# A two-layer graph network on one core: the second layer's output made block by block, a shorter last edge chunk, biases as a 97th row

### What is the reference?

```python
# N = 6250 nodes, E = 200000 edges sorted by dst, 96 features, all float32
def L0(x, src, dst, edge_attr, W_edge, b_edge, eps, W1, b1, W2, b2):
    ea = edge_attr @ W_edge.T + b_edge
    aggr = segment_sum(relu(x[src] + ea), dst, N)
    h = relu(((1 + eps) * x + aggr) @ W1.T + b1)
    return h @ W2.T + b2

def L1(feat, src, dst, W, b):
    m = relu(feat[src]) + 1e-7
    a = exp(m) / segment_sum(exp(m), dst, N)[dst]     # (shifted by the segment's maximum)
    return (feat + segment_sum(a * m, dst, N)) @ W + b

h = relu(layernorm(x));  x = x + L0(h, ...)
h = relu(layernorm(x));  x = x + L1(h, ...)
```

### Which lines change?

Three things change. In the second layer each block's transposed quotient is added to the features in a small tile `node_t`, multiplied by the weights two blocks behind the block matmuls (`finish`), added to the residual rows of that block (`add_final`), and stored at once; for this the residual is written to memory after layer one and read back block by block on ScalarE's DMA queue. In the first layer the last chunk gathers and sums its three tiles that hold edges instead of eight, and its count matmuls are put ahead of the wait for its rows. Both dense layers' biases become a 97th row of their weights against a row of ones (set by GpSimd memsets and one VectorE memset); the two VectorE adds of the biases to the residual go, as does a memset that the block matmuls, now over 125 partitions instead of 128, no longer need.

```diff
+T_END = -(-E // P) % T
...
-assert NB % BU == 1
+FIRST = 2
+LAST = FIRST + (NB - FIRST) // BU * BU
...
-        w2s = sb("w2s", [D, D])
-        wgs = sb("wgs", [D, D])
+        w2s = sb("w2s", [D + 1, D])
+        wgs = sb("wgs", [D + 1, D])
         b1c = sb("b1c", [D, 1])
         epsc = sb("epsc", [D, 1])
         epsp = sb("epsp", [D, 1])
-        b2c = sb("b2c", [NP, D])
-        bgc = sb("bgc", [NP, D])
+        final = sb("final", [P, BU, D])
+        node_t = sb("node_t", [P, 2, P])
...
-        uT = acc[:, 1, 0:N]
-
-        h1t = zone[0:D, 0:NB * P]
+        uT = planes[0:D + 1, NW:NW + N]
+
+        h1t = zone[0:D + 1, 0:NB * P]
...
-            for buf, b in ((b2c, b2), (bgc, bg)):
-                sp.dma_start(buf[:, :], b.to_broadcast([NP, D])).then_inc(w_in, 16)
-            for buf, w in ((wet[0:D, :], w_edge_t), (w1s[:, :], w1_t), (w2s[:, :], w2_t), (wgs[:, :], wg),
-                           (b1c[:, :], b1)):
+            for buf, w in ((wet[0:D, :], w_edge_t), (w1s[:, :], w1_t), (w2s[0:D, :], w2_t), (w2s[D:D + 1, :], b2),
+                           (wgs[0:D, :], wg), (wgs[D:D + 1, :], bg), (b1c[:, :], b1)):
...
+                sp.wait_ge(node_out, NG)
+                sp.dma_start(residual.rearrange("(p j) d -> p j d", j=NJ), xs[:, :, :]).then_inc(residual_out, 16)
...
+                sp.wait_ge(node_out, 2 * NG)
+                sp.dma_start(out.rearrange("(p j) d -> p j d", j=NJ), xs[:, :, :]).then_inc(out_done, 16)
+                sp.wait_ge(out_done, 16)
             sp.end_ifs()
-            sp.wait_ge(node_out, 2 * NG)
-            sp.dma_start(out.rearrange("(p j) d -> p j d", j=NJ), xs[:, :, :]).then_inc(out_done, 16)
-            sp.wait_ge(out_done, 16)
...
+            chunk_rows(NC // IS, NC % IS - 1, T_END)
+
+            pool.wait_ge(layer_summed, 1)
+            nc.gpsimd.memset(planes[D:P, NW:NW + N], 1.0).then_inc(ones_ready, 1)
+            nc.gpsimd.memset(zone[D:P, NS * CE:NB * P], 1.0).then_inc(ones_ready, 1)
...
+                pe.wait_ge(ones_ready, 2)
...
+            def last_chunk(c, u):
+                values = load(pe, flat_meta, c * MW, SC + GC + 2,
+                              [(CB - 1) * 512] * SC + [NPAIR] * GC + [MAXWIN, NC * MAXWIN])
+                pe.wait_ge(row_done, c + 1)
+                for g in range(GC):
+                    count_steps(c, u, g, values[g * GS:(g + 1) * GS], values[SC + g])
+                pe.wait_ge(msg_done, c + 1)
+                pe.wait_ge(onehot_done, c + 1)
+                pe.wait_ge(acc_done, c + 1)
+                for t in range(T_END):
+                    last = nc.tensor.matmul(sum_ps[u % 2][:, 0:WIN], msg[:, u % 2, t, :], onehot[:, u % 2, t, :],
+                                            start=(t == 0), stop=(t == T_END - 1))
+                last.then_inc(sum_done, 1)
+                more_sums(0, u, values[SC + GC], values[SC + GC + 1])
...
+                    chunk(i, u)
+            for u in range(NS - 1):
+                chunk(NC // NS - 1, u)
+            last_chunk(NC - 1, NS - 1)
...
-                            ps[:, u % 2, 0:4 * D], blocks[u % 3].rearrange("p (d j) -> p j d", j=NJ)[:, j, :],
-                            table16[:, j, :], start=(j == 0), stop=(j == NJ - 1))
+                            ps[:, u % 2, 0:4 * D], blocks[u % 3][0:NP].rearrange("p (d j) -> p j d", j=NJ)[:, j, :],
+                            table16[0:NP, j, :], start=(j == 0), stop=(j == NJ - 1))
...
+                def finish(b, u):
+                    pe.wait_ge(soft_added, b + 3)
+                    pe.wait_ge(final_ready, b + 1)
+                    nc.tensor.matmul(ps[:, 4 + u % 2, 0:D], node_t[0:D + 1, u % 2, :], wgs[:, :],
+                                     start=True, stop=True).then_inc(final_ps, 1)
+
+                pe.wait_ge(ones_ready, 2)
                 block_sums(0, 0, 1)
-                with pe.Fori(0, NB // BU) as i:
-                    for u in range(1, BU + 1):
-                        block_sums(i * BU + u, u, i * (BU // 3) + (u // 3 + 1))
-                        turn(i * BU + (u - 1), u - 1)
+                block_sums(1, 1, 1)
+                turn(0, 0)
+
+                def block(b, u, n):
+                    block_sums(b, u, n)
+                    turn(b - 1, u - 1)
+                    finish(b - 2, u - 2)
+
+                with pe.Fori(0, (LAST - FIRST) // BU) as i:
+                    for u in range(FIRST, FIRST + BU):
+                        block(i * BU + u, u, i * (BU // 3) + (u // 3 + 1))
+                for b in range(LAST, NB):
+                    block(b, b, b // 3 + 1)
                 turn(NB - 1, NB - 1)
+                finish(NB - 2, NB - 2)
+                finish(NB - 1, NB - 1)
...
+                node_layer(update_ready, 1, h1t[:, 0:N], wgs, 1)
             pe.end_ifs()
-
-            node_layer(update_ready, 1, h1t[:, 0:N], wgs, 1)
...
+                def rows_of(b):
+                    n = P if (b + 1) * P <= N else N - b * P
+                    return n, slice(b * P, b * P + n)
+
+                def residual_load(b, u, rows_at, n=P):
+                    act.dma_start(final[0:n, u % BU, :], residual[rows_at, :]).then_inc(residual_in[u % BU], 16)
+
+                def final_store(b, u, rows_at, n=P):
+                    act.wait_ge(final_ready, b + 3)
+                    act.dma_start(out[rows_at, :], final[0:n, u % BU, :]).then_inc(final_out[u % BU], 16)
+
+                act.wait_ge(residual_out, 16)
+                for b in range(BU - 2):
+                    residual_load(b, b, rows_of(b)[1])
+                for b in range(2):
+                    final_store(b, b, rows_of(b)[1])
+                    residual_load(b + BU - 2, b + BU - 2, rows_of(b + BU - 2)[1])
+
+                with act.Fori(0, (NB - BU - 1) // BU) as i:
+                    for u in range(2, 2 + BU):
+                        b = i * BU + u
+                        final_store(b, u, bass.ds(b * P, P))
+                        act.wait_ge(final_out[(u - 2) % BU], (i + ((u - 2) // BU + 1)) * 16)
+                        residual_load(b + BU - 2, u + BU - 2, bass.ds((b + (BU - 2)) * P, P))
+                for b in range((NB - BU - 1) // BU * BU + 2, NB):
+                    n, rows_at = rows_of(b)
+                    final_store(b, b, rows_at, n)
+                    if b + BU - 2 < NB:
+                        n, rows_at = rows_of(b + BU - 2)
+                        act.wait_ge(final_out[(b - 2) % BU], ((b - 2) // BU + 1) * 16)
+                        residual_load(b + BU - 2, b + BU - 2, rows_at, n)
+                for u in range(BU):
+                    act.wait_ge(final_out[u], len(range(u, NB, BU)) * 16)
...
+            nc.vector.memset(node_t[D:P, :, :], 1.0)
...
-            chain(nc.vector.tensor_tensor(xs[:, :, :], xs[:, :, :], per_feature(b2c), ALU.add))
...
+            def last_rows(c):
+                ea = by_bank[:, 0, 0:T_END, :]
+                dve.wait_ge(ea_done, c + 1)
+                dve.wait_ge(rows_in[c % RS], (c // RS) * (16 * T) + 16 * T_END)
+                nc.vector.tensor_tensor(ea, ea, rows[:, c % RS, 0:T_END, :], ALU.add).then_inc(add_done, 1)
+                dve.wait_ge(add_done, c + RS + 1)
+                nc.vector.tensor_scalar(msg[:, c % 2, 0:T_END, :], ea, 0.0, None, ALU.max).then_inc(msg_done, 1)
...
-                for u in range(NS):
-                    period(i, u0 + u, values[u], not ends or u + 1 < NS)
+                for u in range(NS - 1):
+                    period(i, u0 + u, values[u])
+                    if not ends or u + 2 < NS:
+                        next_rows(i, u0 + u)
+                u = NS - 1
+                if not ends:
+                    period(i, u0 + u, values[u])
+                    next_rows(i, u0 + u)
+                else:
+                    for g in range(GC):
+                        pair_hots(i, u0 + u, g)
+                    last_rows(NC - 1)
+                    take_sums(0, u0 + u - 1, i * RS + (u0 + u - 1), values[u])
...
-            chain(nc.vector.memset(planes[D:P, 0:NJ * 2 * D], 0.0))
...
-            norm(1, lambda: chain(nc.vector.tensor_tensor(xs[:, :, :], xs[:, :, :], per_feature(bgc), ALU.add)))
+            norm(1, lambda: None)
...
                 def add_aggregate(b, slot):
                     dve.wait_ge(soft_turned, b + 1)
-                    to = h1t[:, bass.ds(b * P, P)]
-                    nc.vector.tensor_tensor(to, to, ps[0:D, 2 + slot, 0:P], ALU.add).then_inc(soft_added, 1)
+                    nc.vector.tensor_tensor(node_t[0:D, slot, :], h1t[0:D, bass.ds(b * P, P)], ps[0:D, 2 + slot, 0:P],
+                                            ALU.add).then_inc(soft_added, 1)
+
+                def add_final(b, u, i, n=P):
+                    dve.wait_ge(final_ps, b + 1)
+                    dve.wait_ge(residual_in[u % BU], (i + (u // BU + 1)) * 16)
+                    to = final[0:n, u % BU, :]
```

(95 more changed lines are left out.)

### What does the profiler show before the change?

The page is one execution under the profiler, slowest core; times in us unless marked ns, Lnnn a source line. Parts: engine busy times, 40 slices in busy tenths (PEclk is TensorE's granted clock), DMA queues, the critical chain, the costliest instruction groups (busy, mean ns, idle before and its releaser), DMA issues.

```text
span 2628.8 us, 44854 instructions
## 1 busy us (share of the span) xinstructions
PE 1883.5 (72%) x11681; PEld 1573.8 (60%) x11682; DVE 1870.5 (71%) x3943; ACT 758.3 (29%) x1242; POOL 1519.2 (58%) x1578
## 2 busy tenths in 40 slices
PE   1567776776766766667767676666776738999996
PEld 1256665655555655556656565555555627888885
DVE  7999998887777877878777788777878582222222
ACT  3000112222223333334444444444545431000000
POOL 0777777777777777777777777777777200000000
PEclk9888888888888888888888888888888859999996
DMA  5134444444444444444444454444544205555550
GB/s 153 35 74 97 106 105 103 116 103 110 107 107 128 116 117 130 116 126 126 130 131 125 129 139 134 128 132 132 148 132 137 55 25 200 199 199 199 199 199 37
DMA packets 130424, 327.71 MB, mean 125 GB/s; under 512 B 38330, under 2 KB 88506, under 8 KB 114106
## 3 DMA queue, kind: packets, MB, share of 16 engines
q1 hardware_dynamic: 23662, 168.99, 21.2%
q0 software_dynamic: 50176, 77.17, 13.8%
q10 hardware_dynamic: 56448, 80.31, 8.8%
HBM read 241.24 MB, written 85.08 MB: 124 GB/s over the span
## 4 chain that ended last, share of the span: by engine, by line
POOL 54%; PE 18%; issue 18%; DVE 3%; DMA 1%; POOLq 0%; ACT 0%; DVEq 0%; ACTq 0%
POOL rows_buf L433 54%; PE ps L648 15%; PE ps L510 2%; DMA rows_buf<-table,index 1%; PE ps L629 0%; PE ps L591 0%; DVE ps L1016 0%; DVE zone L1095 0%; PE ps L500 0%; PE ps L656 0%; DVE features_buf L802 0%; POOLq L438 0%; DVE features_buf L813 0%; DVE features_buf L1102 0%; DVE stat L800 0%
## 5 line engine op out<-in xcount | busy, mean ns | idle before, releaser
L433 POOL DMA_INDIRECT rows_buf<-table,index x1568 | 1515.9, 967 | 542.0 <-issue 539.9
L591 PE MATMUL ps<-zone,planes 128*128 128x400 f16 x2352 | 618.6, 379 | 583.5 <-DVE zone L1037 497.1
L1037 DVE TENSOR_SCALAR zone<-iota_c,planes 128x400 f16<-128x400 int16 x2352 | 669.0, 336 | 97.9 <-issue 89.6
L591 PEld LDWEIGHTS ps<-zone,planes 128*128 128x128 f16 x2352 | 251.3, 107 | 759.7 <-issue 702.3
L721 ACT ACTIVATE features_buf<-ps 128x800 f16<-128x800 f32 x392 | 327.9, 836 | 1310.8 <-PE ps L591 1307.1
L500 PEld LDWEIGHTS ps<-wet,zone 128*128 128x128 f32 x3136 | 546.8, 248 | 35.2 <-issue 29.6
L500 PE MATMUL ps<-wet,zone 128*128 128x96 f32 x3136 | 531.2, 328 | 0.0
L487 PE MATMUL ps<-onehot,features_buf 128*96 128x128 f32 x3136 | 423.6, 280 | 0.0
L487 PEld LDWEIGHTS ps<-onehot,features_buf 128*96 128x96 f32 x3136 | 389.9, 171 | 11.1 <-issue 0.7
L1016 DVE TENSOR_TENSOR ps<-ps,rows_buf 128x768 f32<-128x768 f32 x196 | 188.3, 961 | 259.5 <-DMA rows_buf<-table,index 237.7
L820 DVE TENSOR_TENSOR planes<-ps,planes 128x1536 f16<-128x1536 f32 x196 | 341.3, 1741 | 0.0
(11 more groups left out here) (150 smaller groups left out, 576.6 us busy)
## 6 DMA issues: line engine op xcount, KB each, us to landing
counts<-features_buf ACTq DMA_DIRECT2D x392, 200.0 KB
zone<-edge_t SPq DMA_DIRECT2D x98, 768.0 KB
rows_buf<-counts SPq DMA_DIRECT2D x32, 1600.0 KB, 6.1
planes<-counts SPq DMA_DIRECT2D x17, 1600.0 KB, 6.2
rows_buf<-table,index POOLq DMA_INDIRECT x1568
xs<-x SPq DMA_DIRECT2D x2, 1171.9 KB
table<-features_buf SPq DMA_DIRECT2D x1, 2343.8 KB
out<-xs SPq DMA_DIRECT2D x1, 2343.8 KB
```

What stands on the lines that cost most here:

```text
L433: nc.gpsimd.indirect_dma_start(out=into[:, t, :], out_offset=None, in_=table, in_offset=bass.IndirectOffsetOnAxis(ap=at[:, t:t + 1], axis= ...
L591: nc.tensor.matmul(count_ps[:, bass.ds(banks[k], WC)], row_hot[:, u % 2, g * GS + k, :], pair_hot[:, g * GS + k, :], start=False, stop=Fal ...
L1037: last = nc.vector.tensor_scalar(pair_hot[:, k, :], iota_c[:, :], step_pair[:, bass.ds(i * (RS * SC) + (u * SC + k), 1)], None, ALU.is_equal)
```

### What were the times without the change?

| | before |
|---|---|
| time, median of 3 runs | 2635.28 us (2631.04 to 2641.24) |
| the profiled execution | 2630.62 us, span 2628.8 us |
| TensorE's mean granted clock | 0.861 of full |
| PE busy | 1883.5 us (72%) |
| DVE busy | 1870.5 us (71%) |
| ACT busy | 758.3 us (29%) |
| POOL busy | 1519.2 us (58%) |
| chain that ended last, by line | POOL gathers L433 54%; issue 18%; PE block matmuls L648 15%; PE dense products L510 2%; DMA of gathered rows 1% |
| gathers (L433) | 1568, mean 967 ns, idle before them 542.0 us in all, of which 539.9 us issue and 2.1 us for the VectorE add of L1016 |

### Faster or slower?

New time over old: 0.9826, so faster.

| | before | after |
|---|---|---|
| time, median | 2634.07 us (4 runs, 2631.04 to 2641.24) | 2589.02 us (4 runs, 2586.12 to 2592.91) |
| the profiled execution | 2630.62 us, span 2628.8 us | 2592.91 us, span 2591.1 us |

The ratio after to before is 0.9826, with a 95% interval of 0.9801 to 0.9851: 45 us less by the medians. The two profiled executions lie 37.7 us apart.

What follows compares the result with a forecast made beforehand. Three stretches were taken to set the end: layer one's gathers (GpSimd), the second norm (VectorE), and the block loop with what follows (TensorE, then the store). 8 + 3 + 41 - 8 = 44 us saved gave 2591 us, range 2580 to 2604.

Steps and rivals of the forecast that it cites:

- The stretch behind the last block: After the last block's matmuls: of 48 us, about 7 stay (softmax, two small matmuls, two adds, small store); 41 us saved.
- The price in the loop: Block loop on TensorE: 49 more products at 0.13 to 0.3 us each cost 6 to 15 us, likeliest 8.
- The strongest way to be slower: Block loop: slower weight loads from 125 partitions or TensorE waiting for VectorE, 1.2 us a block, 2650 us; slower overall 0.03.
- The second norm: VectorE before the block loop: the 5.15 us bias add goes, but VectorE then waits for the ReLU; 3 us saved.
- The end of layer one: Five gathers fewer, last rows some 6 us sooner, counts meanwhile; first dense product at about 2072 instead of 2080.20, 8 us saved.

Runs made afterwards that it cites:

- its control: The changed kernel with only the loaded values that engines wait against first held at zero or above; 2596.13 us, ratio to before 0.9863.

### Why was the prediction right, and where its steps missed?

The forecast was 2591 us; 2589.02 was measured. The main cause is the end of the kernel: between the last block's matmuls and the end lay 48.0 us and now lie 7.3. With the second layer's end put back alone, the kernel took 2626.7 us against 2596.1 for its control, 30.6 us more, which is the 41 us of that stretch less the 9 us that the products cost in the loop. That the forecast lies within 2 us of the median is in part luck: it added up to 44 us saved, and its terms as the two traces show them add up to 37.7.

- **The stretch behind the last block.** Forecast: 7 us stay, 41 are saved. Measured: 7.3 and 40.7. Of these, 24.5 us are softmax, branch, 50 products (which the profile counts as 100 instructions) and adds (2580.76 to 2608.98 before, 2583.76 to 2587.48 after), and 16.2 us the store (19.8 to 3.6). The prediction took the store's length from the trace and did not ask why it was so long. With the products in the loop and the output written at the end from blocks of 128 rows, the store took 11.3 us: half of its gain is not overlap but how the store is made, its layout by the DMA share, though its queue changed with it. The products were dear where they stood, too. TensorE had been nearly idle before them (busy 0.31 us from 2581 to 2586), and then worked without a break at half the full clock. The windows of the kernel before in these products, and then of the kernel after in the loop (granted clock behind the five busy times):

```profile
2590.00:2607.00 17.00, 17.00 (x80) 17.00 (x80) 5.23 (x8) 0.00 (x0) 0.00 (x0) 0.50 0.00 1
```

```profile
2400.00:2420.00 20.00, 20.00 (x127) 17.36 (x126) 5.46 (x20) 0.00 (x0) 0.00 (x0) 1.00 0.63 232
```

  The 50 products took 21.95 us behind the last block, 0.44 each, and 0.20 each in the loop, where the granted clock is 1.00. Their operand is also laid out differently there, and no run separates the two.
- **The price in the loop.** Forecast: 6 to 15 us, likeliest 8, because TensorE has no gap between blocks. Measured: 9.3 us in the trace, blocks 8.43 us apart instead of 8.24. With the product taken out of the loop, and adds, loads and stores left in, blocks were 8.24 us apart and the kernel 8.8 us faster. So all of it is TensorE's own time, 0.20 us for each product. The size was near, but its reason was misread: the 1.03 us that were read as eight matmuls in a row are four products of the program, two instructions each, so 0.26 us and not 0.13 for each. A product that stands alone is therefore not dearer than one in a row, and the lower bound of 6 us had no ground. The strongest way to be slower, slower loads of weights from 125 partitions or a wait for VectorE, did not come: 50 matmuls took 8.13 us as before, and the LDWEIGHTS 141 ns on average in both kernels.
- **The second norm.** Forecast: 3 of the bias add's 5.15 us. Measured: ScalarE's ReLU ended at 2140.54 before and VectorE's copy began at 2143.40, 2.9 us later, behind the bias add; after, the ReLU ended at 2137.65 and the copy began at 2137.68. So 2.8 us were saved, and the wait for ScalarE took back the rest of the add. No run puts the biases back alone; this rests on the two traces.
- **The end of layer one, the step that missed most.** Forecast: 8 us, because the last rows land 6 us sooner and the counts run beside them. In the trace the first dense product started 6.0 us earlier and the second only 2.9. The first part of the miss is the closings. With the counts ahead of the rows, what remains is a ping-pong of TensorE's counts with ScalarE's clearing of their banks, one round in 2.6 to 3.1 us (clearings at 2064.61, 2067.20, 2069.78 and 2072.87); VectorE came to the rows 12 us after the last gather without waiting for them. The second part is TensorE's clock. The windows of the two traces at the start of the first dense product, before and then after (granted clock behind the five busy times):

```profile
2080.00:2085.00 5.00, 4.80 (x23) 3.73 (x24) 3.04 (x1) 3.62 (x10) 0.00 (x0) 1.00 0.10 39
2085.00:2090.00 5.00, 5.00 (x26) 3.83 (x25) 5.00 (x1) 5.00 (x13) 0.00 (x0) 1.00 0.00 0
```

```profile
2075.00:2080.00 5.00, 5.00 (x13) 3.40 (x12) 0.00 (x0) 2.70 (x6) 5.00 (x2) 0.50 0.00 0
2080.00:2085.00 5.00, 5.00 (x24) 3.72 (x23) 0.00 (x0) 4.50 (x12) 1.05 (x1) 0.94 0.00 0
```

  Before, the product ran at a granted clock of 1.00, the upper level (2.4 GHz), and took 10.8 us; after, its first 6 us ran at 0.50, the lower (1.2 GHz), and it took 13.9. In the ping-pong ahead of it TensorE was busy 1.86 us of 5 (2065 to 2070, still at 1.00), and from 2070 to 2075 the granted clock was 0.53. Not every such kernel shows it: of five traces, each of another kernel with this three-tile last chunk, four have 13.5 to 13.9 us, and one, that with the single store, 10.8. All three traces with an eight-tile last chunk have 10.8, so the slower product goes with the shorter chunk, but not always. The Trainium skill, "TensorE: Matmul & The Clock Gate", section "What's actually happening", says that one kernel measures 6, 11 or 14 matmuls at the lower clock in different runs, counted from its start; no run here shows two traces of one kernel.

  With the last chunk put back as before alone, the kernel was 8.8 us slower than its control by the times (10.5 by the ratios to the kernel before on each one's chip, 6.5 by the spans) and 3.2 us by the trace, counted from the row add of the chunk before the last. So this part is worth something between 3 and 11 us, and that size stays open. With all eight tiles gathered and summed, but the counts ahead of the rows, the kernel took 2597.9 us against 2596.1 for its control, and 7 us less than with the old chunk: the order of the counts is what counted, and the five tiles gave nothing that shows.

The forecast was 8 + 3 + 41 - 8 = 44 us. The pair of traces shows 2.9 + 2.8 + 40.7 - 9.3 us, and 0.6 more between the norm and the first block: 37.7 us. The medians are 45 us apart; the other 7 us are where these two executions lie in the spread of their kernels.

### What carries over to other kernels?

Work that stands alone behind a loop bound by one engine is worth moving into it when the other engines and the DMA queues are idle there: one pays only the bound engine's own time (0.20 us a block here, 9 us in all) and gets back nearly the whole serial stretch (41 of 48 us). The stretch can be dearer than its work: here its products ran at half the clock that they get in the loop. Before crediting overlap with a store's time, look at the DMA share while it runs: it was 0.3 here with nothing else going on, and another way to store the same bytes gave 8.5 us without any overlap. Before a price is read from a group of rows, the group's count has to be held against the program, since one float32 matmul shows as two instructions here. And a term read as "the rows come 6 us sooner" holds only until the next chain, here the counts against ScalarE's clearing, takes over.

### What did the runs show of the hardware?

The output store from 125 partitions, each with a 19.2 KB run (50 nodes of 384 bytes), moved 120 to 144 GB/s at a DMA share of 0.28 to 0.34; the same bytes from 128 partitions in rows of 384 bytes moved about 300 GB/s at a share above 1. The store with the longer runs was the slower one. The Trainium skill, "DMA: Bandwidth & Descriptors", section "Why a DMA increments its semaphore by 16 and not by 1", says that a copy goes to the largest number of DMA engines, up to 16, that divides the slowest dimension of both its sides; an estimate by that rule is 5 for 125 partitions and 16 for 128. The share of 0.3 in this trace agrees with 5 of 16 (0.31). No run here changed the number of partitions alone; the length of the runs and the queue changed with it.

A float32 product with weights of 97 by 128 and 96 columns costs 0.20 us between float16 matmuls at a granted clock of 1.00. Four float32 products of 128 by 128 with 96 columns in a row took 1.03 us at that clock, and 50 of 97 by 125 in a row 21.93 us at a granted clock of 0.50. Each shows as two instructions in the profile.
